# Reordering the end of the partial turn and the start of turn 0 in a fused mixer, attention and FFN kernel

### What is the reference?

```python
def attention_fwd(x, wq, wk, wv, wo, n_heads=32):          # 32 images, 64 tokens, 1024 channels
    xq = rotary_pos_emb((x @ wq.T).reshape(B, T, n_heads, hd))
    xk = rotary_pos_emb((x @ wk.T).reshape(B, T, n_heads, hd))
    xv = (x @ wv.T).reshape(B, T, n_heads, hd)
    scores = jnp.einsum('bqhd,bkhd->bhqk', xq, xk) * scale
    scores = jnp.where(causal[None, None], scores, NEG_INF)
    probs = jax.nn.softmax(scores.astype(jnp.float32), axis=-1).astype(xq.dtype)
    out = jnp.einsum('bhqk,bkhd->bqhd', probs, xv).reshape(B, T, C)
    return out @ wo.T
...
K = jnp.exp(dtA[:, :, None] * t)                           # token mixer, 64 modes, 1024 channels
K = jnp.einsum('chn,hnl->chl', Cc, K)                      # h = 2.0 * K.real
...
w_l = dequant_kbit(qweight, lut4, B_L)                     # 4-bit codes, table of 16 per output row
w_h = dequant_kbit(qweight, lut8, B_H)
y = jnp.where(mask[..., None], y_h, y_l) + bias            # mask: norm of the row above 64
...
h = _L0_tok_ref(L0_tok_A_abslog, L0_tok_A_phase, x, 1024)
h = h + _L0_attn_ref(_layernorm(h, axis=-1), L0_attn_wq, L0_attn_wk, L0_attn_wv, L0_attn_wo)
h = h + _L0_ffn_ref(_layernorm(h, axis=-1), L0_ffn_qweight, L0_ffn_lut4, L0_ffn_lut8, L0_ffn_bias)
```

### Which lines change?

In the partial turn, VectorE splits the keys (`lo8(k_t)`) and the first half of the values ahead of weight pieces 4 and 5, and the rows of tile 1 (`lo8(x_t)`) ahead of pieces 6 and 7 and of the second value half; ScalarE copies tile 1's rows ahead of the second value half too, with a wait for both value products, which read the old rows. TensorE's four weight transposes of block 0, ScalarE's and VectorE's split of that block (`dq_hi`, `dq_lo`) and VectorE's build of the index of block 1 (`dq_index(1)`) leave the partial turn and stand in turn 0: the transposes behind the second chunk of scores, the index and the split behind the first chunk's sums. In turn 0 the first query product is no longer split around the first chunk of scores, and its first half waits for the first half of tile 1's rows alone. The block's combination (`dq_comb_hi`, `dq_comb_lo`) moves down in turn 0 as well. All other turns are unchanged.

```diff
--- before.py
+++ after.py
@@ -495,16 +495,21 @@
 
             def body(t, att, qkv, ln, j, odd):
                 u = t + 1
+                start = isinstance(t, int) and t == 0
                 if qkv:
-                    pe.wait_ge(S["xt_lo"], 2 * u + 2)
+                    pe.wait_ge(S["xt_lo"], 2 * u + 1 if start else 2 * u + 2)
                     if att and not (isinstance(t, int) and t == 0):
                         pe.wait_ge(S["h1_ready"], 2 * t - 1)
                     product(G[0], x_t, Q, 0, S["q_pe"], FRONT)
+                if start:
+                    pe.wait_ge(S["xt_lo"], 2 * u + 2)
+                    product(G[0], x_t, Q, 0, S["q_pe"], BACK)
                 if att and qkv:
                     pe.wait_ge(S["q_stacked"], 16 * 12 * (t + 1))
                     pe.wait_ge(S["k_stacked"], 16 * 12 * (t + 1))
 
                 def score_chunk(c):
+
                     if c >= 2:
                         pe.wait_ge(S["s_masked"], 4 * t + c - 1)
                     for slot in range(CH):
@@ -585,13 +590,15 @@
                     return
 
                 if att:
-                    if not (isinstance(t, int) and t == 0):
+                    if not start:
                         pe.wait_ge(S["ot_lo"], 2 * t)
                     score_chunk(0)
-                if qkv:
+                if qkv and not start:
                     product(G[0], x_t, Q, 0, S["q_pe"], BACK)
                 if att:
                     score_chunk(1)
+                if start:
+                    weight_transposes(0)
                 if qkv:
                     if att:
                         pe.wait_ge(S["h1_ready"], 2 * t)
@@ -652,8 +659,8 @@
                     pe.wait_ge(S["ot_lo"], 2 * t + 2)
                     pe.wait_ge(S["v_lo_ready"], 2 * u + 1)
                     output(t, 0)
-                weight_transposes(u)
                 if att:
+                    weight_transposes(u)
                     output(t, 1)
 
 
@@ -870,7 +877,10 @@
                 if att and qkv:
                     if isinstance(t, int) and t == 0:
                         act.wait_ge(S["w_lo"], PIECES)
-                    dq_comb_hi(t, j if odd else j - 1, not odd)
+                        exps(0)
+                        dq_hi(0, 0, False)
+                    else:
+                        dq_comb_hi(t, j if odd else j - 1, not odd)
                 if not qkv:
 
                     values_half(t, 0, G[1])
@@ -922,18 +932,25 @@
                     dq_terms(14, 15)
                     dq_terms(15, 16)
                     o_piece_hi(7)
+                    act.wait_ge(S["v_pe"], 2)
+                    hi8(x_t, M[0], M[1], S["xt_pe"], S["xt_hi"], 2, XS)
                     values_half(u, 1, G[2])
-                    hi8(x_t, M[0], M[1], S["xt_pe"], S["xt_hi"], 2, XS)
-                    dq_hi(u, j, odd)
                     return
 
-                exps(0)
+                start = isinstance(t, int) and t == 0
+                if not start:
+                    exps(0)
                 act.wait_ge(S["kt_pe"], 2 * u)
                 act.wait_ge(S["h1_stored"], 16 * t)
                 act.wait_ge(S["cln_step"], 2 * t)
                 scale_half(u, 0, G[0], S["q_pe"], S["q_scaled"])
-                dq_terms(0, 2)
-                exps(1)
+                if start:
+                    exps(1)
+                    dq_comb_hi(0, 0, False)
+                    dq_terms(0, 2)
+                else:
+                    dq_terms(0, 2)
+                    exps(1)
                 dq_terms(2, 4)
                 scale_half(u, 1, G[1], S["q_pe"], S["q_scaled"])
                 p_hi(0)
@@ -1350,26 +1367,37 @@
                     o_piece_lo(3)
                     rotate_half(u, 1, G[0], S["k_scaled"], S["k_rotated"])
                     dq_masks(12, 16)
+                    lo8(k_t, M[2], M[3], S["kt_hi"], S["kt_lo"], 2 * u, 1.0)
+                    values_half(u, 0, G[1])
                     o_piece_lo(4)
-                    values_half(u, 0, G[1])
                     o_piece_lo(5)
-                    lo8(k_t, M[2], M[3], S["kt_hi"], S["kt_lo"], 2 * u, 1.0)
+                    lo8(x_t, M[0], M[1], S["xt_hi"], S["xt_lo"], 2, XS)
+                    values_half(u, 1, G[2])
                     o_piece_lo(6)
                     o_piece_lo(7)
-                    values_half(u, 1, G[2])
-                    lo8(x_t, M[0], M[1], S["xt_hi"], S["xt_lo"], 2, XS)
+                    return
+
+                start = isinstance(t, int) and t == 0
+                if not start:
+                    dq_comb_lo(t, j if odd else j - 1, not odd)
+                masked(0)
+                if start:
+                    masked(1)
+                    summed(0)
                     dq_index(1)
-                    dq_lo(u, j, odd)
-                    return
-
-                dq_comb_lo(t, j if odd else j - 1, not odd)
-                masked(0)
-                dq_masks(0, 4)
-                masked(1)
-                summed(0)
-                rotate_half(u, 0, G[0], S["q_scaled"], S["q_rotated"])
-                summed(1)
-                masked(2)
+                    dq_lo(0, 0, False)
+                    rotate_half(u, 0, G[0], S["q_scaled"], S["q_rotated"])
+                    summed(1)
+                    dq_masks(0, 4)
+                    masked(2)
+                    dq_comb_lo(0, 0, False)
+                else:
+                    dq_masks(0, 4)
+                    masked(1)
+                    summed(0)
+                    rotate_half(u, 0, G[0], S["q_scaled"], S["q_rotated"])
+                    summed(1)
+                    masked(2)
                 rotate_half(u, 1, G[1], S["q_scaled"], S["q_rotated"])
                 p_lo(0)
                 dq_masks(4, 8)
@@ -1553,8 +1581,11 @@
                     less_max(0)
                     less_max(1)
                     normed(0)
+                start = isinstance(t, int) and t == 0
+                if start:
+                    normed(1)
                 dq_adds(1, 2)
-                if att:
+                if att and not start:
                     normed(1)
                 dq_adds(2, 3)
                 if att:
```

### What does the profiler show before the change?

The page is one execution under the profiler, slowest core; times in us unless marked ns, Lnnn a source line. Parts: engine busy times, 40 slices in busy tenths (PEclk is TensorE's granted clock), DMA queues, the critical chain, the costliest instruction groups (busy, mean ns, idle before and its releaser), DMA issues.

```text
span 1113.0 us, 21202 instructions
## 1 busy us (share of the span) xinstructions
PE 1039.9 (93%) x7392; PEld 554.1 (50%) x7392; DVE 844.0 (76%) x1607; ACT 512.8 (46%) x833; POOL 603.0 (54%) x518
## 2 busy tenths in 40 slices
PE   0795979999999999999999999999999988999998
PEld 0674435455555555554545555554545444455553
DVE  8997897768696868777686968687776867877764
ACT  6455555463645445454536354454545453222221
POOL 1673557474655647374746556473747463645441
PEclk9998989999999999999999999999999998999999
DMA  3587431322323132313223231323141247342301
GB/s 102 205 295 258 171 77 34 116 51 67 77 72 75 51 84 80 86 31 117 47 68 74 74 75 49 85 78 89 28 120 47 70 113 285 152 152 76 114 39 76
DMA packets 59420, 110.13 MB, mean 99 GB/s; under 512 B 14192, under 2 KB 32752, under 8 KB 59376
## 3 DMA queue, kind: packets, MB, share of 16 engines
q1 hardware_dynamic: 59376, 109.56, 31.7%
HBM read 51.85 MB, written 31.59 MB: 75 GB/s over the span
## 4 chain that ended last, share of the span: by engine, by line
PE 44%; DVE 23%; POOL 13%; issue 11%; ACT 3%; DMA 2%; SPq 2%; POOLq 0%; DVEq 0%; ACTq 0%
PE bank L461 24%; PE bank L684 13%; POOL s_work L1529 7%; PE bank L452 4%; POOL s_work L1538 4%; DVE s_work L1255 3%; DVE s_work L1099 3%; DVE s_weights L1077 2%; DMA s_work<-h_scratch 2%; POOL s_work L1533 2%; DVE s_work L1224 1%; SPq L320 1%; ACT s_work L826 1%; DVE s_weights L1083 1%; DVE s_work L1231 1%
## 5 line engine op out<-in xcount | busy, mean ns | idle before, releaser
L461 PE MATMUL bank<-s_weights,s_work 128*128 128x512 f16 x3072 | 692.6, 381 | 5.2 <-DVE s_work L1112 4.7
L461 PEld LDWEIGHTS bank<-s_weights,s_work 128*128 128x128 f16 x3072 | 293.0, 98 | 339.5 <-DVE s_work L1112 5.3
L1529 POOL TENSOR_TENSOR s_work<-s_work 128x512 f32<-128x512 f32 x240 | 317.3, 1322 | 91.6 <-ACT s_work L845 79.8
L845 ACT ACTIVATE s_work<-s_work 128x512 f32<-128x512 uint16 x256 | 178.7, 716 | 127.9 <-POOL s_work L1529 74.2
L684 PE MATMUL bank<-s_weights 128*128 128x512 f16 x672 | 147.5, 379 | 0.0
L819 ACT ACTIVATE s_work<-s_work 128x512 f32<-128x512 f32 x64 | 40.4, 631 | 159.2 <-POOL s_work L1533 159.2
L1143 DVE SCALAR_TENSOR_TENSOR s_work<-bank,s_work 64x512 f16<-64x512 f32 x64 | 44.0, 688 | 78.9 <-ACT s_work L790 78.4
L684 PEld LDWEIGHTS bank<-s_weights 128*128 128x128 f16 x672 | 65.6, 98 | 76.3
L1533 POOL TENSOR_TENSOR s_work<-s_work 128x512 f32<-128x512 f32 x64 | 66.7, 1042 | 65.1 <-DVE s_work L1227 65.1
L1255 DVE TENSOR_SCALAR s_work<-s_work 128x512 uint16<-128x512 uint16 x256 | 96.5, 436 | 2.1 <-ACT s_work L845 2.0
L1516 POOL TENSOR_TENSOR s_work<-s_work,s_eps 128x1 f32<-128x1 f32 x16 | 5.3, 334 | 152.6 <-DVE s_work L1122 152.6
(11 more groups left out here) (117 smaller groups left out, 1188.3 us busy)
## 6 DMA issues: line engine op xcount, KB each, us to landing
s_work<-h_scratch SPq DMA_DIRECT2D x48, 512.0 KB, 4.0
s_work<-s_work SPq DMA_DIRECT2D x384, 64.0 KB, 2.0
s_work<-in_w_t SPq DMA_DIRECT2D x32, 512.0 KB, 4.3
h_scratch<-s_work SPq DMA_DIRECT2D x32, 512.0 KB, 2.9
out_h<-s_work SPq DMA_DIRECT2D x16, 512.0 KB, 2.6
wf_scratch<-s_work SPq DMA_DIRECT2D x7, 896.0 KB, 6.1
s_weights<-wf_scratch SPq DMA_DIRECT2D x7, 896.0 KB, 12.0
s_work<-in_c_t SPq DMA_DIRECT2D x16, 128.0 KB, 2.6
```

The lines of the kernel that those rows point to most:

```text
L461: last = nc.tensor.matmul(bank[:, :], x[:, xp, k], w(k, wp, half), start=(k == 0 and n == 0), stop=(k == KT - 1 and n == 2))
L845: nc.scalar.activation(dq_term[:, v % 2] if v else dq_w, dq_mask[:, v % 4], ACT.Copy, scale=dq_lut[:, v:v + 1]).then_inc(S["dq_termed"], 1)
L1529: Gp.tensor_tensor(dq_w, dq_w, dq_term[:, v % 2], ALU.add).then_inc(S["dq_sum"], 1)
```

### How fast was the old version?

| | before |
|---|---|
| median of 3 runs | 1115.55 us (1114.97 to 1116.44) |
| profiled execution, its own time | 1114.83 us |
| its span | 1113.0 us |
| mean granted clock of TensorE | 0.987 of full speed |
| TensorE busy | 1039.9 us (93%) |
| VectorE busy | 844.0 us (76%) |
| ScalarE busy | 512.8 us (46%) |
| GpSimd busy | 603.0 us (54%) |

### What did the forecast say?

TensorE carries the span, but its query transposes wait for VectorE's fourth mask addition: 14.8 + 4.9 - 1.8 + 2.0 = 19.9 from 155.7 gives 175.6 instead of 176.04; net 0.5 to 1 us gained, 1114.8 us, range 1112.0 to 1116.6.

### What happened to the run time?

Run time stayed within half a per cent, up by 0.23%.

The kernel became slower: 1117.3 us (median of 20 runs, 1116.57 to 1119.57) against 1115.2 us (20 runs, 1113.65 to 1116.71) of the kernel before beside it, a ratio of 1.0023 with a 95% interval of 1.0017 to 1.0029. That is 1.9 to 3.2 us. The profiled execution took 1117.07 us with a span of 1115.3 us; TensorE is busy for 1042.7 us (93%), VectorE for 843.3 us (76%).

What follows compares the result with a forecast made beforehand.

Steps and rivals of the forecast that it cites:

- the hole in TensorE between the partial turn and turn 0: Between last value product and query product: seven microseconds of near-idle plus 1.8 of slow matmuls, which the change would close.
- the first mask addition would come nearly 5 us earlier: On VectorE in turn 0: it can follow the scores at about 155.7 instead of 160.55 us.
- VectorE does no less work: Index build, split and combination's remainder now stand between first and fourth mask addition, adding 4.9 us there.
- the gain would be used up in its stretch: VectorE's first to fourth mask addition in turn 0 takes most of the prize; net 0.5 to 1 us stays.
- the sum of the stretch: VectorE, first to fourth mask addition of turn 0: 14.8 + 4.9 - 1.8 + 2.0 = 19.9 us.
- a gain of 0.4 us: At TensorE's query transposes in turn 0: they start at about 175.6 instead of 176.04 us.
- the path: TensorE's query transposes wait for the fourth mask addition to free the bank; after that order and work are the old ones.
- The wait for the first exponentials: VectorE's wait inside the stretch of turn 0, said to add 0.5 us.
- The index: VectorE's index build, moved into turn 0's stretch, counted at its old 155.23 to 158.91, 3.7 us.
- With the split: Block split on VectorE inside turn 0's stretch, counted as two of 0.4 us beside the index's 3.7.
- The rotation's wait: Second rotation on VectorE in turn 0 waits an estimated 1.5 us, as ScalarE scales its half behind four terms.
- the start: Start of VectorE's stretch, the first mask addition of turn 0, put at 155.7 us, from which 19.9 gives 175.6.

### Why was the prediction wrong?

**The main cause.** The changed kernel is slower because it moved VectorE's index build and block split out of a gap in which VectorE had nothing else to do, into its stretch between the first and the fourth mask addition of turn 0, and the end of the turn hangs on the end of that stretch. The stretch grew from 14.82 to 21.06 us, 6.24 us more, while its start came 4.74 us earlier: 1.50 us lost. With the moved work alone, in the old order of the partial turn, the kernel took 1123.67 us (ratio 1.0081) and the stretch was 21.06 us again; with the new order of the partial turn alone it took 1114.7 us (ratio 1.0001) and the stretch was 14.22.

**What held.** The prediction said that the hole in TensorE between the partial turn and turn 0 would close (it did: 1.41 us of wait where 7 us had been near-idle), that the first mask addition would come nearly 5 us earlier (4.74), that VectorE does no less work and that the gain would be used up in its stretch. Its reading of what moves where was right. Two steps failed: the sum of the stretch, 19.9 us where 21.06 were measured, and the place where its end was made to count. By the trace the forecast was a gain of 0.4 us and 1.5 were lost; of these 1.9 us the path makes 0.7 and the sum 1.3, rounded.

**The step that failed first: the path.** The prediction set VectorE's new end (175.6) against TensorE's old arrival at the query transposes (176.04), took the freeing of the bank there for the last place in the turn where VectorE holds TensorE, and read a gain of 0.4 us. VectorE's own old end was 175.37, so on equal terms the forecast's own sum said a loss of 0.2 us. TensorE's 0.67 us of slack at the transposes was no gain to keep: VectorE's chain runs on, through GpSimd and ScalarE, to the last split probabilities of the turn, which in the kernel before it had ready 0.05 us before TensorE read them, as close as where TensorE stands waiting for them (0.06 us). After the change it came there 1.50 us later. TensorE, 0.98 us later at the transposes, waited another 0.49 us.

**The step that failed second: the sum. The wait for the first exponentials was put at 0.5 us; it took 1.84.** That is 1.34 more, the largest error of the sum. The prediction has no term for the load of the exponentials' table (1.28 us), which had been hidden in a wait. In the changed kernel ScalarE meets two waits in a row ahead of the first exponentials, one for the weight pieces and one for GpSimd, and the load started only after GpSimd's subtraction. With the wait for the pieces moved behind the exponentials the load ran 8 us earlier, VectorE's wait was 0.50 us, the stretch 19.74, and the kernel took 1116.14 us (ratio 1.0014, 1.0005 to 1.0023); in its trace turn 0 ended 1.23 us earlier than in the changed kernel. The Trainium skill (ScalarE: Activation LUTs, What ACT_TABLE_LOAD costs) gives about 1283 ns for the load, which this trace's 1.28 us agrees with, and a further drain of about 1380 ns, which does not show here: the exponentials start 1.29 us after the load's start.

**The index was priced at 3.7 us, as it ran alone; from its first shift to the block's split it took 4.52.** With the split, 5.19 where 4.5 had been forecast. The index build's first four shifts took 1.47 us where they had taken 0.62, in every profile in which they stood beside GpSimd's multiplication by the inverse sums (1.09 us, from 0.17 us behind the shifts' start). Three of the four still took 0.21 to 0.22 us each; the third took 1.07, and the fourth started at 163.0 us, when the multiplication ended (changed kernel). No run took the multiplication away, but with the new order of the partial turn alone, where GpSimd is idle then, all four took 0.22 each. The Trainium skill (SBUF — State Buffer, SBUF: two separate sides) says that a VectorE operation with two inputs in SBUF and a GpSimd operation that reads SBUF lock each other out of a shared port pair, the later one for as long as the earlier one runs. This trace agrees: one shift of four is held, until the multiplication is done.

**The rotation's wait was put at 1.5 us and took 1.10.** This term erred the other way.

**The account closes.** From the 0.2 us of loss that the forecast's own sum gives on equal terms, the terms above (1.34 for the exponentials' wait, 0.69 for index and split together, 0.1 for the start, less 0.4 for the rotation) make 2.0; the masks ran 0.24 us faster than before and a second small wait of 0.23 us went too, which leaves the measured 1.5.

**TensorE's own waits were not the cause.** The 3.17 us wait for the second normed chunk, and the twelve products behind it at 4.45 us for 2.76, look like the loss in the changed profile. With the index build and the split moved lower down in the stretch they were gone, and the kernel took 1119.27 us (ratio 1.0045), slower still. In the changed kernel both were hidden: TensorE still waited 1.70 us behind them for the bank, and 0.49 us later on for the split probabilities.

**What stays open.** The trace accounts for 1.5 us in the first pair of profiles and 2.0 in the second, the timed runs say 1.9 to 3.2. With the new order alone the trace shows 1.45 us of gain and the timed runs none (0.9991 to 1.0010). In every varied kernel the middle of the timed interval lies 1.1 to 2.4 us above the trace's difference, and no single place for it shows in the profiles: behind turn 0's weight transposes the rest of the span is 910.8 and 911.2 us in the two profiles of the kernel before, and 910.95 to 911.4 in the others, and the last value product starts at 142.96 and 143.90 us in the kernel before and at 143.20 to 144.47 in the others. Nor did a run put index and split back alone, with the rest of the change kept; that they are what lengthened the stretch rests on their 5.19 us in it and on the account above.

### What carries over to other kernels?

When work is moved off a visible hole in one engine, write down both ends of the stretch it lands in, on the engine that executes it: what it costs there is its full duration, while in the old place it may have filled an idle time of that engine and cost nothing. Compare an engine's new finish with its own old finish, never with the old arrival of the engine that waits for it: slack at one meeting of the two (0.67 us here) is worth nothing if at a later one there is none (0.05 us). And before two waits are stacked in front of the first exponential, see where the table load will run.

### What did the runs show of the hardware?

- The table load of ScalarE (1.28 us) ran during the wait when one semaphore wait stood ahead of the exponentials (160.19 us before; 150.96 us with the pieces' wait moved away), and after the last wait when two stood there (idle for 7.78 us, then the load at 158.95).
- Four small VectorE shifts took 0.62 us alone and 1.47 us beside a GpSimd multiplication of 1.09 us, in all profiles with that overlap: three of them 0.21 to 0.22 us each, one 1.07 us.
- After 4.79 and 2.33 us of idle TensorE with one 0.65 us burst between them, the granted clock from 175 to 180 us was 0.57, and the next twelve products took 3.96 us for 2.75. After 1.41 us of idle, with 5.34 us of products before it, the products ran at 1.00 (changed kernel, 150 to 155 us).
